# Moving the multiply of the gated feed-forward product from VectorE to GpSimd, with ScalarE copying the up product out of PSUM

**Profile.** How to read it: one execution, slowest core, us unless ns; L and a number is a source line. 1 busy time by engine, 2 the same in 40 slices (tenths; PEclk the granted TensorE clock), 3 DMA queues, 4 the chain that set the end, 5 groups by cost and what they waited for, 6 DMA issues and landing times.

```text
span 1902.9 us, 22218 instructions; the slowest of 8 cores (1871.1 to 1902.9 us)
## 1 busy us (share of the span) xinstructions
PE 1220.2 (64%) x5795; PEld 552.6 (29%) x5795; DVE 1329.8 (70%) x1820; ACT 645.0 (34%) x1051; POOL 498.6 (26%) x338
## 2 busy tenths in 40 slices
PE   1144536365453678998898999533388988983348
PEld 0012212122121233444344444211134443441113
DVE  6789888999994585988888888513674454455653
ACT  2123232332332222343333333322344444454540
POOL 2212222222221122334434343330700000002225
PEclk9977777777776788999999999866689999996669
DMA  9666999999995495687853534588455454465457
GB/s 189 162 132 169 219 222 203 211 224 217 225 191 118 100 157 103 91 144 137 153 126 93 132 92 102 165 266 265 193 155 129 122 139 126 120 193 208 142 166 258
DMA packets 345150, 311.89 MB, mean 164 GB/s; under 512 B 274348, under 2 KB 282940, under 8 KB 343684
## 3 DMA queue, kind: packets, MB, share of 16 engines
q1 hardware_dynamic: 318388, 211.87, 48.0%
q0 software_dynamic: 15408, 78.15, 18.8%
q10 hardware_dynamic: 11232, 20.45, 3.3%
HBM read 197.25 MB, written 108.27 MB: 161 GB/s over the span
## 4 chain that ended last, share of the span: by engine, by line
PE 30%; DVE 27%; issue 17%; SPq 10%; DMA 9%; ACT 3%; POOL 1%; another core or an unknown queue 1%; DVEq 1%; ACTq 0%; POOLq 0%
PE pp L1486 7%; DVE ubuf L887 6%; DVE uam L872 5%; PE pp L1440 5%; PE pp L1360 5%; PE pp L1362 5%; PE pp L1377 3%; PE pp L1518 3%; SPq L470 2%; DVE uam L878 2%; DMA ubuf<-wu_nat 2%; DVE usc L875 2%; DMA ubuf<-wg_nat 2%; SPq L328 2%; SPq L341 2%
## 5 line engine op out<-in xcount | busy, mean ns | idle before, releaser
L1159 POOL TENSOR_TENSOR ubig<-ubig,usc 128x1024 bf16<-128x1024 bf16 (+1 forms) x136 | 253.7, 1865 | 774.5 <-DVE ubig L890 774.5
L1360 PE MATMUL pp<-wgT,xqT 128*128 128x512 bf16 (+1 forms) x816 | 304.7, 381 | 77.2 <-DVE ubuf L867 47.2
L1362 PE MATMUL pp<-wuT,xqT 128*128 128x512 bf16 (+1 forms) x816 | 303.1, 380 | 0.0
L550 ACT ACTIVATE ubig<-ubuf 128x1024 bf16<-128x1024 f32 (+1 forms) x136 | 138.2, 1016 | 446.9 <-DVE ubuf L880 381.3
L1440 PE MATMUL pp<-xn1T,wim 128*128 128x512 bf16 (+1 forms) x896 | 212.8, 397 | 110.4 <-ACT slg L744 104.1
L1288 PE MATMUL pp<-bias,sel 65*128 65x512 bf16 x102 | 45.7, 448 | 312.2 <-DMA xnT<-xnbf 217.9
L872 DVE TENSOR_REDUCE uam<-ubuf 128x64 f32<-128x1024 f32 (+1 forms) x136 | 158.6, 1166 | 67.5 <-ACT ubuf L641 22.2
L1377 PE MATMUL pp<-wdT,hqT 128*128 128x512 bf16 x748 | 177.8, 392 | 39.8 <-ACT g_t L657 23.0
L890 DVE SCALAR_TENSOR_TENSOR ubig<-ubig,ubuf 128x1024 bf16<-128x1024 bf16 (+1 forms) x136 | 177.2, 1303 | 15.2 <-DVE ubuf L887 1.4
L880 DVE TENSOR_TENSOR ubuf<-ubuf,uam 128x1024 f32<-128x1024 f32 (+1 forms) x136 | 171.4, 1261 | 14.2
L887 DVE SCALAR_TENSOR_TENSOR ubuf<-ubig,ubuf 128x1024 f32<-128x1024 bf16 (+1 forms) x136 | 169.2, 1244 | 7.9 <-ACT ubig L550 7.9
(11 more groups left out here) (185 smaller groups left out, 1794.4 us busy)
## 6 DMA issues: line engine op xcount, KB each, us to landing
ys_d<-ysh ACTq DMA_DIRECT2D x78, 256.0 KB, 3.3
xbuf<-xin SPq DMA_DIRECT2D x34, 512.0 KB, 4.8
weE_d<-WeE POOLq DMA_DIRECT2D x32, 512.0 KB, 7.8
wec<-weE_d POOLq DMA_DIRECT2D x8, 2048.0 KB, 16.4
ubuf<-wg_nat SPq DMA_DIRECT2D x22, 512.0 KB, 3.6
ubuf<-wu_nat SPq DMA_DIRECT2D x22, 512.0 KB, 5.5
xs_d<-wq_sb SPq DMA_DIRECT2D x13, 768.0 KB, 8.7
s_scr<-s_t SPq DMA_DIRECT2D x17, 512.0 KB, 7.2
```

Source lines behind the costliest of these rows:

```text
L550: e.activation(out=ubig[i % R][:, 0:width(i)], in_=ubuf[i % R][:, 0:width(i)], func=AF.Abs, scale=BIGK).then_inc(sm("u_big"), 1)
L1159: e.tensor_tensor(out=out, in0=out, in1=each16(usc[r], nb), op=ALU.mult).then_inc(sm("u_full"), 1)
L1360: e.matmul(pp[2 * (s % 3)][:, 0:n], lhs, wgT[:, IFF * k + o:IFF * k + o + n], start=(k == 0), stop=(k == KC - 1))
L1362: ins = e.matmul(pp[2 * (s % 3) + 1][:, 0:n], lhs, wuT[:, IFF * k + o:IFF * k + o + n], start=(k == 0), stop=(k == KC - 1))
```

**Starting point.**

| what | value |
|---|---|
| time, median of 3 runs | 1900.2 us (1895.01 to 1907.38) |
| span of the profiled execution, slowest core | 1902.9 us |
| spans of the 8 cores in it | 1871.1 to 1902.9 us |
| TensorE busy (matmul) | 1220.2 us, 64% |
| VectorE busy | 1329.8 us, 70% |
| ScalarE busy | 645.0 us, 34% |
| GpSimd busy | 498.6 us, 26% |
| chain that ended last, by engine | TensorE 30%, VectorE 27%, issue 17% |

**Task.**

```python
def fp4_quant_dequant(x):                       # blocks of 16 along the last dim
    scale = jnp.max(jnp.abs(xb), axis=-1, keepdims=True) / 6.0
    scale = jnp.maximum(scale, jnp.float32(1e-12))
    xn = xb / scale
    idx = jnp.searchsorted(_MID, jnp.abs(xn))
    q = _GRID[idx] * jnp.sign(xn) * scale
...
gate = fp4_linear(x, w_gate)                    # 1024 -> 2816
y = fp4_linear(x, w_up)                         # 1024 -> 2816
h = jax.nn.silu(gate) * y
return fp4_linear(h, w_down)                    # 2816 -> 1024
...
xn = _layernorm(x, axis=-1)
s = _L0_attn_ref(xn, ...)
g = _silu(_L0_ffn_ref(xn, ...))
x = x + s * g
```

**Patch.** ScalarE now also copies the up product from PSUM to SBUF (up_sb, the half of the x buffer that is given up), and releases the pair of banks. GpSimd multiplies a whole H unit, in its program two units ahead of the one that it scales. VectorE's two multiplies per H unit are gone; it waits for GpSimd's. In the feed-forward stage x is loaded into one buffer, one tile at a time, once the X unit before has been normalised.

```diff
+    up_sb = XB[1]
...
+        def xf_load(t):
+            e.dma_start(out=XB[0], in_=pin["xin"][128 * t:128 * (t + 1), :]).then_inc(sm("x_ld0"), 16)
...
-        x_load(NT)
-        x_load(NT + 1)
+        xf_load(0)
...
+            if kind == "X" and a + 1 < NT:
+                e.wait_ge(sm("x_nrm"), a + 1)
+                xf_load(a + 1)
             unit_io(i)
...
-            if kind == "X" and a + 2 < NT:
-                e.wait_ge(sm("x_nrm"), a + 1)
-                x_load(NT + a + 2)
...
                     e.activation(out=ubuf[i % R][:, o - HB[b][0]:o - HB[b][0] + n], in_=pp[2 * (s % 3)][:, 0:n],
-                                 func=AF.Silu).then_inc(sm("h_silu"), 1)
+                                 func=AF.Silu).then_inc(sm("h_src"), 1)
+                    if s == 2 * b:
+                        wt(e, "h_mul", 3 * a + b)
+                    e.activation(out=up_sb[:, o - HB[b][0]:o - HB[b][0] + n], in_=pp[2 * (s % 3) + 1][:, 0:n],
+                                 func=AF.Copy).then_inc(sm("h_src"), 1)
...
-                for s in (2 * j, 2 * j + 1):
-                    o, n = NSL[s]
-                    part = ubuf[r][:, o - HB[j][0]:o - HB[j][0] + n]
-                    e.wait_ge(sm("h_silu"), 6 * t + s + 1)
-                    e.tensor_tensor(out=part, in0=part, in1=pp[2 * (s % 3) + 1][:, 0:n],
-                                    op=ALU.mult).then_inc(sm("h_mul"), 1)
-                e.wait_ge(sm("h_mul"), 6 * t + 2 * j + 2)
+                e.wait_ge(sm("h_mul"), 3 * t + j + 1)
...
+        def unit_mul(i):
+            if i >= NU or units[i][0] != "H":
+                return
+            t, j = units[i][1:]
+            h = ubuf[i % R][:, 0:width(i)]
+            e.wait_ge(sm("h_src"), 12 * t + 4 * (j + 1))
+            e.tensor_tensor(out=h, in0=h, in1=up_sb[:, 0:width(i)], op=ALU.mult).then_inc(sm("h_mul"), 1)
...
+            if i == NWA + 1:
+                unit_mul(NWA + 2)
+            if i == NWA + 2:
+                unit_mul(NWA + 3)
+            if i >= NWA + 2:
+                unit_mul(i + 2)
             unit_scale(i)
...
-            wt(e, "h_mul", g - 2)
+            wt(e, "h_src", 2 * (g - 2))
```

More of the change, by code:

```diff
@@ L332, in unit_io, with x_load @@
             unit_tx(i)
-        def x_load(n):
-            t = n % NT
-            e.dma_start(out=XB[n % 2], in_=pin["xin"][128 * t:128 * (t + 1), :]).then_inc(sm("x_ld%d" % (n % 2)), 16)
+        def x_load(t):
+            e.dma_start(out=XB[t % 2], in_=pin["xin"][128 * t:128 * (t + 1), :]).then_inc(sm("x_ld%d" % (t % 2)), 16)
+        def xf_load(t):
+            e.dma_start(out=XB[0], in_=pin["xin"][128 * t:128 * (t + 1), :]).then_inc(sm("x_ld0"), 16)
         def x_tx(t):
@@ L638, in unit_src @@
             if kind == "X":
-                e.wait_ge(sm("x_ld%d" % ((NT + a) % 2)), 16 * ((NT + a) // 2 + 1))
+                e.wait_ge(sm("x_ld0"), 16 * ((NT + 1) // 2 + a + 1))
                 e.wait_ge(sm("u_round"), i - R + 1)
-                e.activation(out=ubuf[i % R][:], in_=XB[(NT + a) % 2], func=AF.Identity,
+                e.activation(out=ubuf[i % R][:], in_=XB[0], func=AF.Identity,
                              bias=ln_ab[:, 2 * a + 1:2 * a + 2], scale=ln_ab[:, 2 * a:2 * a + 1]).then_inc(sm("x_nrm"), 1)
@@ L1405, in pe_program @@
                 if j == 0 and t >= 7:
-                    e.wait_ge(sm("h_silu"), 6 * t)
+                    e.wait_ge(sm("h_src"), 12 * t)
                     z_mm(t - 6, pp[4][:, 256:256 + NEXP])
@@ L1411, in pe_program @@
             down(NT - 2, j)
-        e.wait_ge(sm("h_mul"), 6 * NT)
+        e.wait_ge(sm("h_src"), 12 * NT)
         z_late(NT - 6)
```

**Predicted.** TensorE and VectorE were taken to bound the feed-forward stage together. Per tile, 5.4 us lost against 3.8 us saved made about 1.5 us, over 14 tiles 20 us on 1903 us: likeliest 1920 us, range 1865 to 1945.

**After the run.** Run time went up by 2.7%.

The kernel after takes 1953.75 us (median of 4 runs, 1946.14 to 1960.42), the kernel before 1899.81 us (median of 4 as well): a ratio of 1.0272, 95% interval 1.023 to 1.0313. The page of the kernel after begins so; its chain of waits has VectorE in front, where TensorE and VectorE were about level before.

A forecast was written before the change was run, and what follows sets the result against it.

The forecast's parts named there:

- VectorE sheds 3.8 us per tile: Feed-forward of layer 0: taking the multiply off VectorE saves 684 ns per 512 columns, five and a half per tile, 3.8 us.
- the rest of VectorE's time is mostly small gaps: Feed-forward of layer 0: VectorE is busy 43 of 50 us, the rest mostly small gaps between its instructions.
- GpSimd's and VectorE's two-operand instructions in SBUF exclude each other, and the three new multiplies cost VectorE 5.4 us per tile: Feed-forward tiles: each of three new GpSimd float32 multiplies costs VectorE 1.8 us by blocking, 5.4 us per tile.
- 1.5 us per tile net, for 14 tiles, 20 us: Feed-forward tiles: 5.4 us lost against 3.8 us saved, about 1.5 us longer per tile, 14 tiles, 20 us.
- one x buffer costs a few microseconds once, at most: Start of the feed-forward stage: x in one buffer costs a few microseconds once, at most.
- the banks come free earlier and TensorE's 3.5 us wait per tile goes: Feed-forward tiles: earlier banks remove TensorE's 3.5 us wait; 17 tiles give back 40 us or more, 1860 us; faster by over 1%: 0.25.

**Why the prediction was right in its mechanism and wrong in its size.**

**Main cause of the slower time: GpSimd's float32 multiply blocks VectorE's instructions with two SBUF operands, and pushes GpSimd's scaling (its multiply of each unit by the block scales) onto VectorE's instructions as well.** Between 860 and 1160 us VectorE's instructions were 3.9 us per tile of 128 tokens longer than alone before the change and 8.9 after it. The multiplies that left VectorE gave back 3.8 us, its waits grew from 2.2 to 2.5, and the tile went from 34.2 to 36.0 us. With GpSimd's multiply cut to 16 of up to 1024 columns and everything else of the change kept, the tile fell from 36.0 to about 31.4 us and the kernel was 1.1% faster than before (ratio 0.9891, 0.9844 to 0.9938). With a spare multiply of the full width that nobody waited for, added to the old kernel with x in one buffer, the tile rose from 34.2 to 37.6 us. Of the 5.0 us of new blocking 1.9 stayed with 16 columns (5.8 against 3.9 us). VectorE's multiply from PSUM, beside which GpSimd's scaling used to run, is gone there too; that this is the reason was not tested by itself.

- *Said: VectorE sheds 3.8 us per tile.* A tile showed 3.7 us of multiplies from PSUM, and the mean was 3.8. Right.
- *Said: the rest of VectorE's time is mostly small gaps.* Of its 4.2 idle us per tile before the change, 2.2 were waits, 1.5 of them for ScalarE's silu, so the gaps were just under half. The sum didn't use this step.
- *Said: GpSimd's and VectorE's two-operand instructions in SBUF exclude each other, and the three new multiplies cost VectorE 5.4 us per tile.* In one tile after the change VectorE's instructions were 9.2 us longer than alone, in one before 3.7 us: 5.5 us more; as a mean over the 8 cores 5.0 more. The Trainium skill, "SBUF — State Buffer", section "Who interferes with whom", says that a VectorE instruction with two SBUF inputs contends with a GpSimd instruction that reads SBUF and that the later one blocks until the first ends, while a reduction never contends. The traces agree: the maximum took 1216 ns before and 1217 after, the normalising of 768 columns, which reads two SBUF operands, 959 and 2644.
- *Said: 1.5 us per tile net, for 14 tiles, 20 us.* This step fell short by 12 us. The pace was 1.8 us worse (34.2 to 36.0), close to the forecast, but VectorE's stretch from the first gate matmul to its last rounding grew from 581.5 to 613.4 us, by 31.9. Eleven steady tiles paid 19.5 of it. Another 5.0 came before the third unit of the first tile, 2.5 in the three tiles behind it and 4.8 in the last two, none of which the forecast had. In the last two tiles VectorE waited up to 7.5 us for a multiply that stood behind GpSimd's s * g + x; with the multiply put ahead of it, 3.7 of the 4.8 us went.
- *Said: one x buffer costs a few microseconds once, at most.* This step failed too, and by more. It cost 11.9 us before the first gate matmul (23.3 to 35.2 us), and 0.5% (1.0013 to 1.009) when it was put into the old kernel alone. The prediction gave this price without a working; what counts is who stands behind the transfer. VectorE's program normalises unit i before it rounds unit i-1, so the missing second x tile held up the rounding of the first, and with it the transpose that TensorE was waiting for. With the second x tile loaded early into the still unused half, the 35.2 us went back to 23.4; at the last rounding 7.1 us of that were left.
- *Said, as the strongest way to a faster kernel: the banks come free earlier and TensorE's 3.5 us wait per tile goes.* The wait did go, from 41.6 to 8.4 us between 750 and 1150 us. But TensorE then waited 32.1 us for ScalarE's silu of the down projection (g_t), behind VectorE by way of ScalarE's order. Freeing the banks earlier moved TensorE's wait here, and no more.

The sum of what was off: 12 us more within the stage, about 10 from its start, and some 9 us ahead of the stage and behind it (3.9 and 5.6) that nothing in the change explains; in the other runs these two parts varied by 5.6 and 7.5 us with the same program. Together these carried the time from the forecast 1920 us past 1945 to 1953.75.

**What to carry to other kernels.**

Before an elementwise product is moved from VectorE to GpSimd, add up the time in which either of them works on two SBUF operands: VectorE's multiply read PSUM and fell beside GpSimd's scaling without harm, GpSimd's reads SBUF, and what VectorE does around it with two SBUF operands is held up. A load that becomes late costs what the program order puts behind it, not its own length; where a buffer is given up, look first at the prologue, in which two are often needed at once. When a wait of TensorE is to be removed, look for the next thing that hangs on the engine that is last.

**What the runs showed of the hardware that was not expected.**

- A VectorE instruction on 64 columns is held off as long as a large one: the one that turns block maxima into scales (L875) took 1.96 us in place of 0.20 beside GpSimd's s * g, and both ended within 0.1 us of each other. It has one tensor operand, so "two operands" alone doesn't describe what is blocked. The same section of the Trainium skill counts tensor_scalar among the instructions that can take the shared pair in a two-port mode.
- The blocking works both ways: GpSimd's scaling took 2.91 us in place of 1.93 when it began inside a VectorE instruction.
- GpSimd's float32 multiply of 1024 columns took 1.89 us where both inputs were the same tile and 2.35 us where they were two.
